# Expert choice in a Flamingo-style stack: router logits in two groups, an unrolled threshold search, one-hots by halves, and turns placed inside the second product

## The diff under test

In `expert_logits` all loops are written out; statistics, normed rows, `xT` and `xT_ps` have two buffers; the copy into `rows` goes from POOL to ScalarE; TensorE's order becomes turn(g + 1), turn_back(g - 1), project(g); VectorE's becomes stats(g + 1), norms(g), logits_out(g - 2). In `choose` the 30 steps are written out with the bit as a constant, `bit` and its shift go, the next trial is made from `step` and the old `cut` in one instruction, and `cut` is updated behind it; `hot_hi` is made first for all experts, `hot_lo` after it in two halves of 16 tiles without the wait between instructions, `hi_t` by 32 instructions of ScalarE, and the products start with the first half. In `choosing_experts` the turn of the next expert's rows moves between the second and the third tile of the second product.

```diff
 expert_logits
-            with pool.Fori(0, NG) as g:
+            for g in range(NG):
                 pool.wait_ge(s["means"], g * G + G)
+                if g >= 2:
+                    pool.wait_ge(s["xn"], (g - 1) * G)
...
-                pool.wait_ge(s["xn"], g * G + G)
-                pool.sem_inc(s["passed"], 1)
-                nc.gpsimd.tensor_copy(rows[:, bass.ds(g * G, G), 0:D], xn[:, :, :]).then_inc(s["rows"], 1)
...
+            def norms(g):
                 dve.wait_ge(s["rstd"], g + 1)
-                if not first:
-                    dve.wait_ge(s["rows"], g)
-                    dve.wait_ge(s["xT_ps"], g)
+                if g >= 2:
+                    dve.wait_ge(s["rows"], g - 1)
+                    dve.wait_ge(s["xT_ps"], g - 1)
...
-            norms(0, True)
-            with dve.Fori(0, NG - 1) as g:
-                norms(g + 1)
-                logits_out(g)
+            stats(0)
+            for g in range(NG):
+                if g + 1 < NG:
+                    stats(g + 1)
+                norms(g)
+                if g >= 2:
+                    logits_out(g - 2)
+            logits_out(NG - 2)
             logits_out(NG - 1)
...
+            def rows_out(g):
+                nc.scalar.activation(rows[:, g * G:g * G + G, 0:D], xn[:, g % 2, :, :], ACT.Copy).then_inc(s["rows"], 1)
...
+            for g in range(NG):
+                xT_out(g)
+                rows_out(g)
+                if g:
+                    lT_out(g - 1)
+            lT_out(NG - 1)
...
-            group(0, True)
-            with pe.Fori(1, NG) as g:
-                group(g)
+            turn(0)
+            for g in range(NG):
+                if g + 1 < NG:
+                    turn(g + 1)
+                if g:
+                    turn_back(g - 1)
+                project(g)
+            turn_back(NG - 1)
 choose
-            with dve.Fori(0, BITS) as i:
-                V.tensor_tensor(trial[:, :], cut[:, :], bit[:, :], ALU.bitwise_or).then_inc(s["b1"], 1)
+            for i in range(BITS):
+                bit = 1 << (BITS - 1 - i)
+                if i == 0:
+                    V.memset(trial[:, :], bit).then_inc(s["b1"], 1)
+                else:
+                    V.scalar_tensor_tensor(out=trial[:, :], in0=step[:, :], scalar=bit, in1=cut[:, :], op0=ALU.bitwise_or, op1=ALU.bitwise_or).then_inc(s["b1"], 1)
+                    V.tensor_tensor(cut[:, :], cut[:, :], step[:, :], ALU.bitwise_or).then_inc(s["b4"], 1)
                 dve.wait_ge(s["b1"], i + 1)
...
-                V.scalar_tensor_tensor(out=step[:, :], in0=cnt_ps[:, 0:E], scalar=float(TOP), in1=bit[:, :], op0=ALU.is_ge, op1=ALU.mult).then_inc(s["b3"], 1)
+                if i:
+                    dve.wait_ge(s["b4"], i)
+                V.tensor_scalar(step[:, :], cnt_ps[:, 0:E], float(TOP), float(bit), ALU.is_ge, ALU.mult).then_inc(s["b3"], 1)
                 dve.wait_ge(s["b3"], i + 1)
-                V.tensor_tensor(cut[:, :], cut[:, :], step[:, :], ALU.bitwise_or).then_inc(s["b4"], 1)
-                V.tensor_scalar(bit[:, :], bit[:, :], 1, None, ALU.logical_shift_right).then_inc(s["b5"], 1)
-                dve.wait_ge(s["b4"], i + 1)
-                dve.wait_ge(s["b5"], i + 1)
...
-                link(V.tensor_tensor(hot_lo[:, :, e, :], lof[:, e, :].unsqueeze(2).to_broadcast([P, B, LO]),
-                                     c.count[:, 0:LO].unsqueeze(1).to_broadcast([P, B, LO]), ALU.is_equal))
+            dve.sem_inc(s["hi"], 1)
...
-            V.tensor_tensor(hi_t[:, :, :, :].rearrange("p t e a -> p t (e a)"), hot_hi[:, :, :, :].rearrange("p t e a -> p t (e a)"),
-                            c.count[:, 0:B].unsqueeze(2).to_broadcast([P, B, E * HI]), ALU.mult).then_inc(s["hot"], 1)
+            for half in range(2):
+                ts = slice(half * (B // 2), (half + 1) * (B // 2))
+                for e in range(E):
+                    lo = V.tensor_tensor(hot_lo[:, ts, e, :], lof[:, e, ts].unsqueeze(2).to_broadcast([P, B // 2, LO]),
+                                         c.count[:, 0:LO].unsqueeze(1).to_broadcast([P, B // 2, LO]), ALU.is_equal)
+                lo.then_inc(s["hot"], 1)
...
+            act.wait_ge(s["hi"], 1)
+            for t in range(B):
+                nc.scalar.activation(hi_t[:, t, :, :], hot_hi[:, t, :, :], ACT.Copy, scale=float(t)).then_inc(s["hi_t"], 1)
...
-            pe.wait_ge(s["hot"], 1)
             for t in range(B):
+                pe.wait_ge(s["hot"], 1 + t // (B // 2))
+                pe.wait_ge(s["hi_t"], t + 1)
 choosing_experts
-                if not last:
-                    turn(e + 1, 1 - par)
                 for j in range(TT):
+                    if j == TT // 2 and not last:
+                        turn(e + 1, 1 - par)
                     if not (first and j < 2):
                         pe.wait_ge(s["y_add"], e * TT + j - 1)
```

More of the change, by code:

```diff
@@ L1580, in expert_logits @@
         bs_sb = sb("bs", [E, 1])
[L1581 to L1585, removed]
+        st = sb("st", [P, 2, G, 6])
+        mv = sb("mv", [P, 2, G, 2])
+        rstd = sb("rstd", [P, 2, G])
+        xn = sb("xn", [P, 2, G, D])
+        xT = sb("xT", [P, 2, KD, G * P])
         lT = sb("lT", [E, G * P])
-        xT_ps = ps("xT_ps", [P, KD, G * P])
+        xT_ps = ps("xT_ps", [P, 2, KD, G * P])
         lT_ps = ps("lT_ps", [P, 512])
@@ L1627, in logits_out @@
                 dve.wait_ge(s["l_ps"], g + 1)
-                nc.vector.tensor_copy(logits[:, :, bass.ds(g * G, G)].rearrange("p e j -> p j e"),
+                nc.vector.tensor_copy(logits[:, :, g * G:g * G + G].rearrange("p e j -> p j e"),
                                       l_ps[:, 0:G * E].rearrange("p (j e) -> p j e", e=E)).then_inc(s["l_sb"], 1)
-            norms(0, True)
-            with dve.Fori(0, NG - 1) as g:
-                norms(g + 1)
-                logits_out(g)
+            stats(0)
[6 more added lines that the diff above has]
+            logits_out(NG - 2)
             logits_out(NG - 1)
@@ L1637, in _, with xT_out @@
         def _(act):
-            act.wait_ge(s["weights"], 32)
[L1639 to L1644, removed]
+            def xT_out(g):
+                act.wait_ge(s["xT_ps"], g + 1)
+                if g >= 2:
+                    act.wait_ge(s["lT_ps"], g - 1)
+                for k in range(KD):
+                    nc.scalar.activation(xT[:, g % 2, k, :], xT_ps[:, g % 2, k, :], ACT.Copy).then_inc(s["xT_sb"], 1)
@@ new lines, in rows_out, with lT_out @@
+            def rows_out(g):
+                nc.scalar.activation(rows[:, g * G:g * G + G, 0:D], xn[:, g % 2, :, :], ACT.Copy).then_inc(s["rows"], 1)
+            def lT_out(g):
+                act.wait_ge(s["lT_ps"], g + 1)
+                if g:
+                    act.wait_ge(s["l_ps"], g)
+                nc.scalar.activation(lT[:, :], lT_ps[0:E, :], ACT.Identity, bias=bs_sb[:, :]).then_inc(s["lT_sb"], 1)
+            act.wait_ge(s["weights"], 32)
+            for g in range(NG):
[3 more added lines that the diff above has]
+                    lT_out(g - 1)
@@ L1646, in _, with turn @@
+            lT_out(NG - 1)
         @block.tensor
         def _(pe):
-            def group(g, first=False):
+            def turn(g):
                 pe.wait_ge(s["xn"], g * G + G)
+                if g >= 2:
+                    pe.wait_ge(s["xT_sb"], (g - 1) * KD)
                 for j in range(G):
                     for k in range(KD):
-                        mm = nc.tensor.transpose(xT_ps[:, k, j * P:(j + 1) * P], xn[:, j, k * P:(k + 1) * P], c.ident[:, :])
+                        mm = nc.tensor.transpose(xT_ps[:, g % 2, k, j * P:(j + 1) * P], xn[:, g % 2, j, k * P:(k + 1) * P], c.ident[:, :])
@@ L1653, in group, with project, turn_back @@
                 mm.then_inc(s["xT_ps"], 1)
+            def project(g):
                 pe.wait_ge(s["xT_sb"], g * KD + KD)
+                if g:
+                    pe.wait_ge(s["lT_sb"], g)
                 for k in range(KD):
-                    mm = nc.tensor.matmul(lT_ps[0:E, :], ws_sb[:, k, :], xT[:, k, :], start=(k == 0), stop=(k == KD - 1))
+                    mm = nc.tensor.matmul(lT_ps[0:E, :], ws_sb[:, k, :], xT[:, g % 2, k, :], start=(k == 0), stop=(k == KD - 1))
                 mm.then_inc(s["lT_ps"], 1)
-                if not first:
+            def turn_back(g):
+                pe.wait_ge(s["lT_sb"], g + 1)
+                if g:
@@ L1679, in choose @@
         total = sb("total", [P, B])
-        bit = sb("bit", [P, E], I32)
         cut = sb("cut", [P, E], I32)
@@ L1707, in choose @@
         by_p_ps, by_t_ps = acc_ps[:, 2, 0:E * LO], acc_ps[:, 3, 0:E * LO]
-        s = named_semaphores(nc, ctx, phase, "chain shifted exp counted part_b b1 b2 b3 b4 b5 flag sums hot by_p zero zeroed rows_full "
+        s = named_semaphores(nc, ctx, phase, "chain shifted exp counted part_b b1 b2 b3 b4 flag hi hi_t sums hot by_p zero zeroed rows_full "
                                  "rows_out num num_out num_back num_ps")
```

(11 more changed lines are left out.)

14 lines of the change are left out of this document (6 added, 8 removed).

## What the kernel has to compute

```python
k = int(CAPACITY_FACTOR * N / E)          # 4096 / 8 = 512
xf = x.reshape(N, D)                      # x is a layer norm of the stream here
route_prob = jax.nn.softmax(xf @ Ws + bs, axis=-1).T
route_vals, routes = jax.lax.top_k(route_prob, k)
xin = xf[routes]
h = jax.nn.gelu(jnp.einsum('ekd,edf->ekf', xin, W1) + b1[:, None, :])
out = jnp.einsum('ekf,efd->ekd', h, W2) + b2[:, None, :]
out = out * route_vals[..., None]
final = jnp.zeros((N, D), dtype=x.dtype).at[routes.reshape(-1)].add(out.reshape(-1, D))
```

## Where the time went without the edit

| | |
|---|---|
| median of three executions | 2836.16 us |
| the profiled execution, its own time | 2830.27 us |
| its span, first to last instruction | 2828.1 us |
| TensorE busy | 2204.2 us (78%) |
| VectorE, ScalarE, GpSimd busy | 44%, 38%, 36% |
| mean granted TensorE clock | 0.884 of full speed |

### Profiler output for the unedited kernel

One profiled execution on the slowest core, in us unless ns is written; L12 is line 12 of the kernel. 1 busy time (PEld: TensorE's weight loads), 2 busy tenths in 40 slices (PEclk: granted clock), 3 DMA queues, 4 the chain that ended last, 5 costly groups with the idle time before them and its releaser, 6 DMA issues. The chain is left out here.

```text
span 2828.1 us, 40494 instructions
## 1 busy us (share of the span) xinstructions
PE 2204.2 (78%) x12940; PEld 1456.0 (51%) x12941; DVE 1253.9 (44%) x3716; ACT 1066.9 (38%) x2765; POOL 1007.7 (36%) x1008
## 2 busy tenths in 40 slices
PE   7999859960999688886999888886602988669797
PEld 5666534530555355564666555554201555458553
DVE  6777556640111366654221555544363000145532
ACT  4666611110333166664222566665100222045232
POOL 6887633323111155553000443444201233128400
PEclk9999979985999899998999999998655999875699
DMA  3110000006111200002000000000022333323101
GB/s 122 48 39 9 1 27 0 0 12 242 50 38 41 83 13 16 16 2 71 7 0 0 23 9 16 9 2 1 32 89 91 82 92 92 73 88 95 38 0 60
DMA packets 82769, 122.05 MB, mean 43 GB/s; under 512 B 12044, under 2 KB 66095, under 8 KB 79024
## 3 DMA queue, kind: packets, MB, share of 16 engines
q1 hardware_dynamic: 72768, 103.06, 11.3%
q0 software_dynamic: 9552, 16.95, 2.7%
q10 hardware_dynamic: 288, 0.00, 0.0%
HBM read 89.42 MB, written 31.48 MB: 43 GB/s over the span
## 5 line engine op out<-in xcount | busy, mean ns | idle before, releaser
L712 ACT ACTIVATE a_p<-a_s_ps,a_negm 128x128 f32<-128x128 f32 x1536 | 443.1, 420 | 199.2 <-DVE a_negm L516 117.7
L419 POOL TENSOR_TENSOR a_fold<-a_p 128x512 f32<-128x512 f32 x192 | 243.9, 1270 | 166.9 <-ACT a_p L712 166.9
L884 PE MATMUL a_w_ps<-c_ident,a_p 128*128 128x128 f32 x1536 | 244.7, 289 | 35.3 <-ACT a_p L712 32.8
L884 PEld LDWEIGHTS a_w_ps<-c_ident,a_p 128*128 128x128 f32 x1536 | 187.9, 148 | 93.5 <-ACT a_p L712 54.1
L162 PE MATMUL f_h_ps<-f_xT,f_w 128*128 128x512 f32 x512 | 225.6, 599 | 9.2 <-ACT f_xT L132 4.8
L665 ACT ACTIVATE a_pT<-a_w_ps 128x512 f32<-128x512 f32 x256 | 161.1, 630 | 95.3 <-PE a_w_ps L884 93.1
L139 ACT ACTIVATE f_h<-f_h_ps,f_b 128x512 f32<-128x512 f32 (+1 forms) x128 | 88.0, 688 | 255.6 <-PE f_h_ps L162 255.6
L516 DVE TENSOR_REDUCE a_negm<-a_s_ps 128x4 f32<-128x512 f32 x256 | 162.3, 677 | 46.5 <-PE a_s_ps L875 46.5
L162 PEld LDWEIGHTS f_h_ps<-f_xT,f_w 128*128 128x128 f32 x512 | 97.8, 193 | 127.0 <-issue 126.6
L520 DVE CUSTOM_DVE_ANT_0 a_s_ps<-a_s_ps,in_sb_rel 128x128 f32<-128x128 f32 x512 | 130.6, 320 | 60.0 <-PE a_s_ps L875 60.0
L1361 DVE SCALAR_TENSOR_TENSOR ro_h<-ro_u_ps,ro_xs,ro_sg 128x512 f32<-128x512 f32 x39 | 29.3, 751 | 244.9 <-PE ro_u_ps L1422 244.9
(11 more groups left out here) (375 smaller groups left out, 4433.9 us busy)
## 6 DMA issues: line engine op xcount, KB each, us to landing
ce_w<-in_f_w SPq DMA_DIRECT2D x16, 1024.0 KB, 8.0
in_sb_cT<-in_ctxT SPq DMA_DIRECT2D x16, 512.0 KB, 4.2
ga_nm<-neg_max_dram SPq DMA_DIRECT2D x64, 128.0 KB, 3.0
slot_rows<-pad SPq DMA_DIRECT2D x13, 387.0 KB, 6.8
ro_xs<-slot_rows SPq DMA_DIRECT2D x39, 129.0 KB, 2.1
rows_dram<-rows SPq DMA_DIRECT2D x4, 1056.0 KB, 12.0
x_sb<-in_x SPq DMA_DIRECT2D x4, 1024.0 KB, 9.3
ro_wg<-in_f_gate SPq DMA_DIRECT2D x1, 4096.0 KB, 13.8
```

The source lines that it names most:

```text
L419: G_.tensor_tensor(fold1[:, two, :, :], p[:, u % 2, two, :, 0:S // 2], p[:, u % 2, two, :, S // 2:S], ALU.add).then_inc(s["fold1"], 1)
L712: e = nc.scalar.activation(p[:, u % 2, i, a, :], s_ps[:, i, a, :], ACT.Exp, scale=(1.0 if rel is None else -1.0), bias=negm[:, u % 2, i, a ...
L884: last = nc.tensor.transpose(bank(u, i)[:, a * P:(a + 1) * P], p[:, u % 2, i, a, :], ident[:, :])
```

## A guess before measuring

It took one-at-a-time chains and waits between engines as the bound, with TensorE bounding the experts' stage except for gather waits. Gains of 14 + 20 + 9 + 30.5 = 73.5 us gave 2763 us, range 2750 to 2776.

## Timing with the edit

Change in run time: -2.9%.

The changed kernel takes 2752.92 us (median of four executions, 2747.59 to 2758.23) against 2835.95 us: a ratio of 0.9706 with a 95% interval of 0.9687 to 0.9726, 83 us less. The forecast was 2763 us, with a range of 2750 to 2776 us. The profiled execution took 2752.3 us, its span is 2750.5 us, 77.6 us shorter than before.

The account below looks back on a forecast made before the run.

Parts of the forecast that it names:

- The logits stage: Logits stage in `expert_logits`: two buffers and new orders gain 14 us, ends 6 and 22.
- The ring: Logits stage: each round is norms, turn, turn back, logits, statistics, norms in line, 5.4 us fast or 7.05 us slow.
- It will swing. I take the middle: Logits stage: TensorE's clock rises and falls, so 14 us is taken between gains of 6 and 22.
- a slow round: Logits stage: a round with TensorE at 1.2 GHz takes 7.05 us, TensorE working all the time.
- the rival with the clock up: Logits stage: the clock stays up, gain 22 us for 14, 2755 us in all; chance 0.18.
- The forecast's own case: Whole kernel: none of the rivals holds, 2763 us with its own range of 2757 to 2770; chance 0.54.
- The search: Search in `choose`: a step falls from 2.26 to 1.56 to 1.65 us, gain 20 us, ends 18 and 21.
- The one-hots: One-hots in `choose`: products start at 12.1 us, with the first half; gain 9 us, ends 7 and 10.
- The turns: Experts' second product: the moved turn removes gather waits and slow clock, six rounds of 29.3 us, gain 30.5 us.
- a wait kept: Experts' stage: half of the gather waits stay or the clock still falls, gain 21 us or less, 2773 us; chance 0.08.
- a step still at 2.26 us: Search: written out, VectorE still needs 2.26 us a step, 2783 us in all; chance 0.02.
- a ring of scatters: Experts' stage: the moved wait delays scatters and so later gathers, a growing round, above 2836 us; chance 0.01.

Follow-up runs that it names:

- the last: The changed kernel itself, nothing altered, run once more on the same chip as the kernel before: 2751.11 us, ratio 0.9708.

## Afterwards

### Why the prediction was right or wrong

**The logits stage** is the term that was mis-sized: 21.1 us in the first trace and 22.0 in the last, for 14. The ring was read rightly, a round of 5.35 us for 5.4 and a wait of 2.17 us where 2 were foretold. What failed is the step "It will swing. I take the middle". I had priced a slow round with all of its work slow, 7.05 us, and set the 68% of work against the 71% that had a clock of 0.62. The traces show the clock up in nearly all rounds (0.84 and 0.82 with the fill). The slow round was priced wrongly too: in the middle rounds it is paced by turn and turning back, 2 us, and a slow projection costs 0.12 us, as it lies in the gap. Only in the last round, where nothing is left to wait for, does it cost 1.7 us. So the rival with the clock up, 22 us, had the case and, at 2755 us for 2752.92, the time; it had been given 0.18. The forecast's own case, 2757 to 2770 us, missed it, and the wide range held it. Why the clock falls in just one of these projections stays open. By the rule of the Trainium skill, "TensorE: Matmul & The Clock Gate", section "What's actually happening", that the array falls back only after it has stood idle, the clock stays up and the term is 8 us larger, which is nearer to what was measured; but the projection at 2014.07 us ran slow though no gap before it was over 1.47 us, as at 1986.20 us before, so the trace doesn't bear it out in full.

**The search**: 20.8 for 20, 1.56 us a step at the low end of the two bounds; the cut doesn't hold the flag.

**The one-hots**: 9.2 for 9, products from 12.2 us after the first high one-hot for 12.1. The feared cost of two waits a tile doesn't show: 9.6 us from the first product to `num` for 9.3 before, where the changed kernel's other trace has 9.0.

**The turns**: 32.7 for 30.5. Six rounds of 29.1 us for 29.3 gave 31.7, and the first round, not in the sum, 0.95; that part is the clock of its first product, and the changed kernel's other trace has 0.05. The split is shown by the turn put back: 21.4 us of waits, forecast 21.0, and 11.5 beside them, forecast 9.5.

**The sum** was 73.5 and the stages gave 83.8; other code gave 6.2 back in this pair of traces, and the medians lie 83 us apart. The rivals of a wait kept, of a step still at 2.26 us and of a ring of scatters are refuted, the last by a gather that has 3.1 us of slack.

### What to carry to other kernels

Two buffers don't make a pipeline: write down for each wait what stands behind it on its engine and ahead of its releaser on the other, and go round; here one copy, one group too early, kept 6.9 to 7.8 us. A wait of TensorE can cost more than its length: behind 3.4 us of wait the product ran 1.4 us longer. Such a wait goes for nothing if other work of the same engine is put ahead of it. When a clock or a size is uncertain, ask first, round by round, whether the slower case would fill a gap that is there anyway: the same slow projection cost 0.12 us in one round and 1.7 us in another.

### What was not expected

An untouched program starts a stage up to 12.7 us earlier or later from trace to trace, on one chip up to 11 us, with the same instructions ahead of it. TensorE's clock rose and fell in the changed logits stage, where no gap behind the first turn passed 1.5 us. And `hi_p` in bfloat16 takes GpSimd 3745 ns for 1024 columns, where a copy of 1024 float32 columns of the normed rows took it 1037 ns in the kernel before; what of the difference is the multiplication and what VectorE's work beside it stays open.
